# A top-half attention block with routed feed-forward: the end rebuilt, and three orders changed in the loop

**Trace summary.** The page is one execution under the profiler, slowest core; times in us unless marked ns, Lnnn a source line. Parts: engine busy times, 40 slices in busy tenths (PEclk is TensorE's granted clock), DMA queues, the critical chain, the costliest instruction groups (busy, mean ns, idle before and its releaser), DMA issues. The chain is left out here.

```text
span 1373.3 us, 21954 instructions
## 1 busy us (share of the span) xinstructions
PE 944.6 (69%) x6024; PEld 563.4 (41%) x6024; DVE 1135.4 (83%) x3247; ACT 1110.0 (81%) x1676; POOL 737.3 (54%) x2074
## 2 busy tenths in 40 slices
PE   5852266677777777777777777646677777668996
PEld 4630133333443444333334333323333333446675
DVE  2756989999999999999999999799999999945132
ACT  1328899999999999999999999949999999951321
POOL 3005756666666666666666666665666666620100
PEclk9965555655555555555555555556655666658698
DMA  4630111111111111111111111101111113110000
GB/s 131 219 126 9 16 17 17 17 17 17 17 17 17 17 18 17 17 17 17 17 17 17 17 17 16 17 9 18 17 17 17 17 17 70 17 10 1 7 4 12
DMA packets 74137, 37.43 MB, mean 27 GB/s; under 512 B 44660, under 2 KB 67320, under 8 KB 73992
## 3 DMA queue, kind: packets, MB, share of 16 engines
q1 hardware_dynamic: 73992, 35.84, 13.7%
HBM read 27.95 MB, written 7.87 MB: 26 GB/s over the span
## 5 line engine op out<-in xcount | busy, mean ns | idle before, releaser
L680 ACT ACTIVATE signs<-arena,trial 128x1601 int8<-128x1601 f32 x512 | 830.1, 1631 | 41.5 <-POOL trial L586 30.0
L912 PE MATMUL ps<-qst,kst 74*128 74x256 bf16 (+1 forms) x832 | 305.6, 377 | 196.7 <-DVE drop L1479 124.0
L915 PE MATMUL ps<-ident_b,drop 128*128 128x128 bf16 (+1 forms) x1664 | 310.0, 289 | 0.0
L1272 DVE MAX8 cand<-y 128x8 f32<-128x228 f32 (+1 forms) x896 | 279.8, 383 | 10.1
L1452 DVE TENSOR_SCALAR_CACHE_REDUCE arena<-ps,shift 128x1601 f32<-128x1601 f32 x128 | 240.0, 1875 | 20.3 <-PE ps L962 13.7
L691 ACT ACTIVATE arena<-ps 128x512 f32<-128x512 f32 (+1 forms) x448 | 221.0, 562 | 41.2 <-PE ps L915 40.9
L962 PE MATMUL ps<-kst,qst 72*128 72x512 bf16 (+1 forms) x512 | 192.1, 528 | 88.4 <-DVE arena L1452 85.0
L531 POOL TENSOR_SCALAR trial<-sgn,nunit,base 128x1 f32<-128x1 f32 x128 | 89.8, 712 | 302.6 <-ACT signs L680 302.6
L1266 DVE SCALAR_TENSOR_TENSOR y<-arena,trial 128x1601 f32<-128x1601 f32 x128 | 240.9, 1882 | 7.3 <-ACT signs L680 5.1
L915 PEld LDWEIGHTS ps<-ident_b,drop 128*128 128x128 bf16 (+1 forms) x1664 | 225.1, 135 | 40.5
L930 PE MATMUL ps<-arena,V_all 128*9 128x256 f32 (+1 forms) x1664 | 215.1, 608 | 33.8 <-ACT heads_q L706 33.1
(11 more groups left out here) (187 smaller groups left out, 1153.6 us busy)
## 6 DMA issues: line engine op xcount, KB each, us to landing
kst<-k_parts SPq DMA_DIRECT2D x192, 75.0 KB
k_parts<-arena SPq DMA_DIRECT2D x12, 400.2 KB, 4.2
arena<-in_ctxT SPq DMA_DIRECT2D x4, 800.5 KB
arena<-in_ctx SPq DMA_DIRECT2D x4, 768.0 KB
qst<-q_parts SPq DMA_DIRECT2D x192, 12.0 KB
q_parts<-arena SPq DMA_DIRECT2D x36, 64.0 KB, 1.6
qst<-tops SPq DMA_DIRECT2D x128, 0.5 KB
V_all<-in_W SPq DMA_DIRECT2D x1, 1536.0 KB
```

The costliest lines, as they stand in the source:

```text
L680: act.activation(signs[:, k, :], S_at(g, k), ACT.Sign, bias=trial[:, col(t)], scale=-1.0, accum_out=sgn[r % 2][:, col(t)]).then_inc(s_cnt[ ...
L912: pe.matmul(ps_x(x)[0:m, q:q + L], kst[0:3 * PART + 2, n % HR, c * P:c * P + m], qst[0:3 * PART + 2, n % HR, :], start=True, stop=False)
L915: mm = pe.matmul(ps_x(x)[0:m, q + t * P:q + t * P + P], drop[h * QT + t][:, c * P:c * P + m], ident_b[:], start=False, stop=(t == QT - 1))
L1272: dve.max(cand[:, k, 8 * i:8 * i + 8], y[k % 2][:, i * SEG:e])
```

**Starting point.**

| | us |
|---|---|
| median of 3 runs | 1371.95 (1371.55 to 1375.23) |
| the profiled execution | 1375.08 |
| span of its trace | 1373.3 |
| VectorE busy | 1135.4 (83%) |
| ScalarE busy | 1110.0 (81%) |
| TensorE matmul busy | 944.6 (69%) |
| GpSimd busy | 737.3 (54%) |

**Computes.**

```python
x = x + xattn(layernorm(x), ctx, ctx)        # 16 heads of 8
#   scores = Q K^T / sqrt(8); keep the top 800 of 1601; softmax over them; times V; Wo
h = layernorm(x)
e = argmax(h @ Wr.T)                         # one of 8 experts for each token
inter = gelu(h @ W1[e] + b1[e])              # 128 -> 512
y = inter @ Wo + bo + h
x = x + layernorm(y, eps=1e-12) * gamma + beta
```

**Patch.** In the loop: GpSimd computes the secant weights for each half of a group (two tiles) right after that half's step, in place of once for all four; TensorE sums the flags before the value product of the group before; ScalarE copies the second half's value parts after four counts, not after two. At the end: the calls for the last groups and the batches are written out in a new order on each engine; the standard deviations are taken on GpSimd by a power and one Newton step, not by a square root on ScalarE with a reciprocal on VectorE; expert masks use one PSUM bank at a time; the feed-forward output alternates between two banks; the first-layer biases and `picks` lie elsewhere.

```diff
 # GpSimd, loop (g is the group being counted)
-    first_step(g, 0); first_step(g, 1); after_first(g)
-    second_step(g, 0); second_step(g, 1); after_second(g)
+    first_step(g, 0);  after_first(g, 0);  first_step(g, 1);  after_first(g, 1)
+    second_step(g, 0); after_second(g, 0); second_step(g, 1); after_second(g, 1)
     third_step(g, 0); third_step(g, 1); highest(g); judge(g - 1)
-            def weigh(f, stiff):
-                pool.tensor_tensor(i_off[:], f, f, ALU.mult)
+            def weigh(f, k, stiff):              # k: the two columns of the half
+                i = i_off[:, k]
+                pool.tensor_tensor(i, f, f, ALU.mult)
                 ...
 # ScalarE, loop
     counts(0, 0)
-    copy_parts(s - 4, 1)
     counts(0, 1)
+    copy_parts(s - 4, 1)
     counts(1, 0)
-    heads_out(s - 4, 1)
     counts(1, 1)
     exps(0, 3)
+    heads_out(s - 4, 1)
     counts(2, 0)
     ...
 # TensorE, loop
+    marks(s - 3)
     values_of(s - 4, 1)
-    add_parts(s - 4, 1)
-    marks(s - 3)
     exps(0, 3)
+    add_parts(s - 4, 1)
     scores(s, 1)
     ...
```

```diff
 # GpSimd, end
+            def deviation(b, n, eps, done):
+                ...
+                pool.tensor_scalar(var, var, eps, None, ALU.add)
+                pool.tensor_tensor(dev, var, half, ALU.pow)        # half holds -0.5
+                pool.tensor_tensor(new, dev, dev, ALU.mult)
+                pool.tensor_tensor(new, new, var, ALU.mult)
+                pool.tensor_scalar(new, new, -0.5, 1.5, ALU.mult, ALU.add)
+                pool.tensor_tensor(dev, dev, new, ALU.mult).then_inc(done, 1)
+            third_step(g, 0)                     # g = NG - 1, the last group
+            pool.wait_ge(s_st1, B - 1)
+            deviation(0, B - 1, 1e-5, s_sd1)
+            third_step(g, 1)
 # ScalarE, end
-            def deviation(h):
-                act.activation(estd[h], eag[h][:, :, 1], ACT.Sqrt, bias=eps5[:]).then_inc(s_sd1, 1)
-            def last_deviation(h):
-                act.activation(estd[h], eag[h][:, :, 1], ACT.Sqrt, bias=eps12[:]).then_inc(s_sd2, 1)
 # TensorE, end
-    (round NG + 1)  exps(g - 1, ...), choice_T(0..2), then up(0, 0..3) together
-    (round NG + 2)  values_of(g - 1, 1), marks(g), exps(g, ...), values_of(g, 0)
-    (round NG + 3)  values_of(g, 1), then up(1, 0), heads_back(3), up(1, 1), ...
+            marks(g - 1); mask(0, 0); values_of(g - 2, 1); bias(0); add_parts(g - 2, 1)
+            up_pair(0, 0); exps(g - 1, 0, 3); up_pair(0, 1); exps(g - 1, 3, 6)
+            up_pair(0, 2); exps(g - 1, 6, 9); values_of(g - 1, 0); exps(g - 1, 9, 12)
+            ...
+            up_pair(0, 3); values_of(g - 1, 1); mask(1, 0); add_parts(g - 1, 1)
+            marks(g); bias(1); up_pair(1, 0)
+            exps(g, 0, 9); values_of(g, 0); ...; up_pair(1, 1); values_of(g, 1)
+            ...                                  # the rest of batch 1, then 2 and 3
 # VectorE, end
-    (round NG + 1)  fetch(g - 1), verify(g - 1), mask(g - 1, 0..3), norm(0..2)
-                    select(g, 0), candidates(0), choose(0..2), select(g, 1), candidates(1)
-                    tokens(0, 0), select(g, 2), candidates(2), tokens(0, 1), ..., order(g)
+            select(g, 0); choose(0..2); candidates(0); fetch(g - 1)
+            select(g, 1); verify(g - 1); mask(g - 1, 0..3); tokens(0, 0)
+            candidates(1); select(g, 2); tokens(0, 1); candidates(2); select(g, 3)
+            tokens(0, 2); candidates(3); tokens(0, 3); order(g)
+            tokens(1, 0); fetch(g); verify(g); mask(g, 0..3)
```

More of the change, by code:

```diff
@@ L212, in build @@
         assert used[0] <= 2 * G * NK
-        assert NE + (NE + 2) // 3 < KC and NI == 4 * P and B == 4 and 3 * P <= (B - 1) * H * VD
+        assert NE + (NE + 2) // 3 <= KC - 2 and NI == 4 * P and B == 4 and 3 * P <= (B - 1) * H * VD
         def w1_at(e, c):
@@ L218, in w1_at, with b1_at @@
                     V_all[:, NE + e // 3, e % 3 * P:e % 3 * P + P])
+        def b1_at(c):
+            return V_all[0:NE, KC - 2, c * P:c * P + P] if c < 3 else V_all[0:NE, KC - 1, 0:P]
         kfree = kst_flat[:].bitcast(F32)
[L222 to L226, removed]
+        oneT = [kfree[0:NE, b * T:b * T + T] for b in range(B)]
+        used_b = 2 * B * T
         oneT_b = [kst_flat[0:NE, used_b + b * T:used_b + b * T + T] for b in range(B)]
@@ L325, in build, with bank_x, emptied @@
         ps_heads = ps[:, 7, L:L + QT * VD]
+        XL = 2 * XN * (NG - 1)
+        def bank_x(x):
+            return 4 + (x % XB if x < XL else x % (XB - 1))
+        def emptied(x):
+            return max([v + 1 for v in range(max(0, x - 2 * XB), x) if bank_x(v) == bank_x(x)], default=0)
         def ps_x(x):
-            return ps[:, 4 + x % XB, :]
+            return ps[:, bank_x(x), :]
         def ps_bad(g):
             return ps_x(g * 2 * XN)[0:1, 0:G + 1]
-        CHAIN = [0, 1, 2, 6]
-        UP = [0, 4, 0, 4]
+        CHAIN = [0, 1, 2, 4]
+        UP = [0, 2, 0, 2]
         def ps_chain(b):
@@ L468, in _, with first_layer @@
-            for s in range(NG + 4):
-                on = stages(s)
-                if on[5]:
+            def first_layer():
+                sp.wait_ge(s_av, NT // QT // B * (B - 1))
+                sp.dma_start(V_all[:, 0:NE, 0:3 * P], W1[:, :, 0:3 * P].rearrange("e d n -> d e n")).then_inc(s_ew, 16)
+                for e in range(0, NE, 3):
+                    n = min(3, NE - e)
+                    sp.dma_start(V_all[:, NE + e // 3, 0:n * P].rearrange("p (e n) -> p e n", e=n),
+                                 W1[e:e + n, :, 3 * P:].rearrange("e d n -> d e n")).then_inc(s_ew, 16)
+                sp.dma_start(V_all[0:NE, KC - 2, 0:3 * P], b1[:, 0:3 * P]).then_inc(s_ew, 16)
+                sp.dma_start(V_all[0:NE, KC - 1, 0:P], b1[:, 3 * P:]).then_inc(s_ew, 16)
@@ L471, in _ @@
+            for s in range(NG):
+                if s + 1 < NG:
                     stacked(2 * s + 2)
                     stacked(2 * s + 3)
-                if not on[5]:
-                    epilogue_loads(s)
-                if on[1]:
+                else:
+                    first_layer()
+                if s >= 1:
                     highest(s - 1)
-                if s == NG:
-                    sp.wait_ge(s_x, 2 * XN * (NG - 2))
-                    sp.dma_start(picks, picks_in).then_inc(s_epk, 16)
+            sp.wait_ge(s_msk, G * (NG - 2))
@@ new lines, in _ @@
+            for b in range(B):
+                sp.dma_start(xb[b].rearrange("p (n d) -> p n d", n=QT),
+                             x[b * T:b * T + T, :].rearrange("(n p) d -> p n d", p=P)).then_inc(s_ex, 16)
+            sp.dma_start(picks, picks_in).then_inc(s_epk, 16)
+            highest(NG - 1)
+            sp.wait_ge(s_msk, G * (NG - 1))
+            sp.dma_start(wfs, Wf.rearrange("(c p) d -> p c d", p=P)).then_inc(s_wf, 16)
+            sp.wait_ge(s_msk, G * NG)
+            for dst, src in ((bfb, bf), (gab, gamma), (beb, beta)):
+                sp.dma_start(dst, src.rearrange("(a d) -> a d", a=1).broadcast_to([P, D])).then_inc(s_late, 16)
@@ L606, in judge, with shifted @@
                 pool.tensor_tensor(bad[:], early[:], tied[:], ALU.add).then_inc(s_badr, 1)
[L609 to L638, removed]
+            def deviation(b, n, eps, done):
+                var, dev, new, half = (a[:, b:b + n, :] for a in (eag_all[:, :, :, 1], estd_all, enew_all, c_half))
+                pool.tensor_scalar(var, var, eps, None, ALU.add)
+                pool.drain()
+                pool.tensor_tensor(dev, var, half, ALU.pow)
+                pool.drain()
+                pool.tensor_tensor(new, dev, dev, ALU.mult)
+                pool.drain()
+                pool.tensor_tensor(new, new, var, ALU.mult)
+                pool.drain()
+                pool.tensor_scalar(new, new, -0.5, 1.5, ALU.mult, ALU.add)
+                pool.drain()
+                pool.tensor_tensor(dev, dev, new, ALU.mult).then_inc(done, 1)
+            def shifted(h):
                 for dst, src, vec in ((xnb, xn2, bfb), (x1b, x1, beb)):
@@ L642, in _ @@
                                        vec.unsqueeze(1).broadcast_to([P, QT, D]), ALU.add).then_inc(s_ads, 1)
+            pool.wait_ge(s_st0, B)
+            for s in range(1, NG):
+                g = s - 1
+                first_step(g, 0)
+                after_first(g, 0)
+                first_step(g, 1)
+                after_first(g, 1)
+                second_step(g, 0)
+                after_second(g, 0)
+                second_step(g, 1)
+                after_second(g, 1)
+                third_step(g, 0)
+                third_step(g, 1)
+                highest(g)
+                if g >= 1:
+                    judge(g - 1)
+            g = NG - 1
+            first_step(g, 0)
+            after_first(g, 0)
+            first_step(g, 1)
+            after_first(g, 1)
+            second_step(g, 0)
+            after_second(g, 0)
+            second_step(g, 1)
+            after_second(g, 1)
+            pool.wait_ge(s_ex, 16 * B)
```

(285 more changed lines are left out.)

274 lines of the change are left out of this document (100 added, 174 removed).

**Predicted.** The prediction took ScalarE to bound the loop (145.05 of 150 us busy) and TensorE to carry the end. Loop 4 us slower, end 36 us faster: 1372 + 4 - 36 = 1340 us, range 1322 to 1362 us.

**Outcome.** The edit cost 2.5% of the run time.

The changed kernel took 1405.84 us (median of four runs, 1404.27 to 1417.44) against 1373.24 us for the kernel before in the same runs: a ratio of 1.0249, with a 95% interval of 1.0198 to 1.0300. It is slower by 33 us. The profiled execution took 1417.44 us, the longest of the four, so single times from its trace are up to 1% long.

A forecast was written before the change was run, and what follows sets the result against it.

The forecast's parts named there:

- The first half's weights after step one fit into GpSimd's wait for the counts: Loop, GpSimd: the first half's weights after the first step fit into its wait for counts; no time charged.
- Its only charge for the halves: Loop: the third trial comes about 1 us later, so ScalarE's wait for it grows from 0.7 to about 1.2 us.
- the copy of the value parts: Loop, ScalarE: copying the value parts two counts later removes a wait of about 0.4 us a group.
- The estimate of size: Loop, GpSimd: second-step weights take an estimated 2.0 us for two columns, against 2.43 us for four.
- a saving of the smaller power: Loop, GpSimd: what the smaller power saves is subtracted, leaving the third trial about 1 us later.
- flag sums of no account: Loop: flag sums ahead of the values shorten a wait of VectorE, which is not the limit; no gain counted.
- The end: 36 us forecast: End, about 160 us long and carried by TensorE: 36 us gained, after about 2 us given back.
- gaps of 11 us: End, TensorE: gaps of about 11 us can go with the new order.
- 21 us of slow clock: End, TensorE: much of 21 us of slow clock can go; 69 us of matmuls would be about 48 us.
- 2 us for the deviations: End, GpSimd: about 2 us given back for the last deviations.
- The last group's masks: End: the last group, selected without waiting for the experts' masks, has its own masks some 20 us earlier.
- The other side: Whole kernel: third trial 2 us late every group, 64 us in all, end gains 25 us: about 1411 us; slower chance 0.08.

**Why the prediction was wrong.**

**The main cause.** The secant weights by halves cost 72 us: with them undone alone the kernel took 1333.65 us in place of 1405.84 us. They add ten small GpSimd instructions to each group, GpSimd's round of a group no longer fits beside ScalarE's counts, and ScalarE waits for trials: 64.8 us between 300 and 1100 us of the changed trace, 6.0 us with the weights whole. The other parts of the change gain 39 us together. The chain of work that ended last, followed back through the whole trace, says the same: in the changed kernel it runs mostly through GpSimd and the queue of GpSimd (POOLq, here the drains between dependent instructions), in the kernel with the weights whole through VectorE (DVE).

```profile
POOLq 36%; POOL 28%; issue 21%; PE 7%; DVE 4%; ACT 1%; SPq 1%; DVEq 0%; DMA 0%; ACTq 0%
```

```profile
DVE 54%; ACT 11%; PE 11%; issue 10%; DVEq 8%; POOLq 2%; POOL 2%; SPq 1%; DMA 0%; ACTq 0%
```

In one group of the changed trace ScalarE waits three times (in brackets the wait and what ended it):

```profile
648.45 1.63 ACT L734 ACTIVATE signs<-arena,trial 128x1601 int8<-128x1601 f32 x1 [0.52 <-POOL trial L542]
...
655.02 1.63 ACT L734 ACTIVATE signs<-arena,trial 128x1601 int8<-128x1601 f32 x1 [1.71 <-POOL trial L571]
...
665.45 1.63 ACT L734 ACTIVATE signs<-arena,trial 128x1601 int8<-128x1601 f32 x1 [1.20 <-POOL trial L599]
```

0.52, 1.71 and 1.20 us: the first, the second and the third trial come late, 3.4 us in this group.

**The step that failed: "The first half's weights after step one fit into GpSimd's wait for the counts".** The forecast charged nothing for them. Its only charge for the halves was the third trial, 0.5 us a group or 16 us over 32 groups, which with about 13 us for the copy of the value parts makes its loop 4 us longer. With only the second-step weights by halves that charge was not far off: they cost 22.7 us, and ScalarE waited for the third trial and hardly for the others. The first-step halves, put at nothing, cost 49.5 us on top of these and made the first and the second trial late too (they were not run without the second-step ones). In the traces the loop is 60.4 us longer than before, by the medians about 52 us. GpSimd did wait there, 157.3 us between 300 and 1100 us before, but the time was not free. GpSimd in that place of the changed kernel (L542 is `first_step`, the rows after it are a half's weights):

```profile
641.32 3.01 POOL L542 TENSOR_SCALAR trial<-sgn,nunit,base 128x1 f32<-128x1 f32 x2 [1.74 <-ACT signs L734]
644.40 0.19 POOL L548 TENSOR_SCALAR f_off<-sgn 128x2 f32<-128x2 f32 x1
...
645.47 1.45 POOL L532 TENSOR_TENSOR i_off<-i_off,c_neg 128x2 f32<-128x2 f32 x1
647.06 0.83 POOL L534 TENSOR_TENSOR w_off<-f_off,i_off 128x2 f32<-128x2 f32 x1
648.07 0.67 POOL L542 TENSOR_SCALAR trial<-sgn,nunit,base 128x1 f32<-128x1 f32 x2 [0.18 <-issue]
...
649.90 0.72 POOL L532 TENSOR_TENSOR i_off<-i_off,c_neg 128x2 f32<-128x2 f32 x1
650.76 0.20 POOL L534 TENSOR_TENSOR w_off<-f_off,i_off 128x2 f32<-128x2 f32 x1
```

and VectorE (L1369 is `select`, L1578 `mask`, L1551 `evict`, L1375 `candidates`):

```profile
640.29 1.89 DVE L1369 SCALAR_TENSOR_TENSOR y<-arena,trial 128x1601 f32<-128x1601 f32 x1
642.09 2.02 DVE L1578 TENSOR_SCALAR drop<-arena,thr 128x1601 bf16<-128x1601 f32 x2
644.03 1.87 DVE L1551 TENSOR_SCALAR_CACHE_REDUCE arena<-ps,shift 128x1601 f32<-128x1601 f32 x1
...
645.83 2.01 DVE L1578 TENSOR_SCALAR drop<-arena,thr 128x1601 bf16<-128x1601 f32 x2
647.94 2.19 DVE L1375 MAX8 cand<-y 128x8 f32<-128x228 f32 x7
```

The first step's pair of instructions took 3.01 us beside a `select` and the first pair of masks; the pair after it, beside `candidates`, took 0.67 us. The half's power took 1.45 us against 0.72 us for the next half, and the product after it 0.83 against 0.20 us, beside the second pair of masks. Beside `evict`, from 644.03 us, GpSimd ran at its usual pace. So the first half's weights kept GpSimd until 647.89 us. The second half's counts had ended at 644.4 us, and its first step, which in the old order would have started then, began at 648.07 us, 3.6 us late. This order of events is read from traces; no run took the hindrance by `select` and `mask` away. That the wait is not free is shown by a run: ten instructions put there, after the group's flags, with no result that anything reads, cost 58.9 us.

An estimate for the whole loop agrees with this group. GpSimd's round is the length of a group (a 31st of the time from the first to the last first step) less its waits for counts in a group: 1060.5 / 31 - 143.0 / 23.5 = 28.1 us with the weights whole, 1143.9 / 31 - 44.5 / 22 = 34.9 us with the halves, so 6.8 us more. At their usual pace the halves add 3.7 us (twice 2.28 and twice 2.10 us for 2.63 and 2.43 us), which is less than the 6.1 us that it waited; the other 3 us are what stretched instructions have to account for.

The Trainium skill, page "SBUF — State Buffer", section "Who interferes with whom", says that GpSimd shares a port pair with VectorE, that a VectorE instruction with two SBUF inputs contends with GpSimd's reads, that `tensor_scalar` can enter a mode that takes the pair but not in the form that writes out its accumulator, and that the loser blocks for the whole instruction. The rows agree: `select` (two SBUF inputs) and `mask` (`tensor_scalar`) stretch GpSimd's instructions, `evict` (`tensor_scalar` with an accumulator, here with its input in PSUM) doesn't.

**The estimate of size** was right: 2.0 us for the second-step weights of a half, measured 2.10 us. What was mis-sized was the consequence. By its own figures two halves add 1.6 us to the second-step weights (twice 2.0 us for 2.43 us); the prediction made this a delay of 1 us by a saving of the smaller power that the 2.0 us already hold, then a wait longer by only 0.5 us, for which it gives no reason, and put the waits for the first and second trial at nothing. The three waits in the group above are 3.4 us.

**Copying the value parts later, and flag sums of no account.** The copy's wait of 0.4 us a group did vanish. The prediction held that the flag sums only shorten a wait of VectorE, which it said is not the limit. The two orders together gave 18.4 us with the weights whole (1352.01 us with the old orders, 1333.65 us with the new), about 0.6 us a group, and nothing that can be told from noise with the halves (1403.85 against 1405.84 us). So where GpSimd sets the pace, the shorter waits elsewhere returned nothing here; with the weights whole and both new orders VectorE carries most of the chain, and its wait for the flags, 14.4 us from 300 to 1100 us with the old orders, is gone. Which of the two orders gives the 18 us was not tried.

**The end: 36 us forecast, 20.5 us measured** with the rebuilt end alone (1352.01 against 1372.47 us). The direction and the better clock were right (granted 0.84 and 0.92 of full speed from 1220 to 1260 and from 1260 to 1300 us, where the kernel before had 0.69 and 0.70); 36 us was too much. The parts that the prediction names, gaps of 11 us and 21 us of slow clock less 2 us for the deviations, make 30 us at most; the other 6 us have no source. And not all of the 32 us went: these are the two windows of the kernel with the rebuilt end alone (columns as in the windows of the kernel before).

```profile
1220.00:1260.00 40.00, 38.80 (x248) 29.29 (x249) 23.68 (x82) 10.94 (x25) 1.98 (x10) 0.84 0.03 8
1260.00:1300.00 40.00, 36.74 (x243) 27.54 (x243) 6.61 (x17) 12.72 (x26) 7.27 (x14) 0.92 0.03 6
```

TensorE is still idle for 4.5 us of the 80, and by the prediction's own working (busy time less busy time at full clock) about 9 us of slow clock are left, an estimate: 13 to 14 of the 32 us stayed. Three more rows of that kernel say where time may lie. ScalarE's timeline:

```profile
1204.76 1.40 ACT L765 ACTIVATE arena<-ps 128x256 f32<-128x256 f32 x3 [12.66 <-PE ps L1040]
```

ScalarE waits 12.66 us for TensorE's transposes of the normed batches, which now stand ahead of the last group's final counts; the prediction had no term for it. VectorE's timeline:

```profile
1256.16 3.94 DVE L1572 TENSOR_SCALAR drop<-arena,thr 128x1601 bf16<-128x1601 f32 x4 [1.25 <-issue]
...
1336.18 0.60 DVE L1531 TENSOR_SCALAR arena<-arena 128x128 f32<-128x128 f32 x2 [2.57 <-POOL arena L635]
...
1342.99 0.60 DVE L1531 TENSOR_SCALAR arena<-arena 128x128 f32<-128x128 f32 x2 [2.56 <-POOL arena L635]
```

The last group's masks begin at 1256.16 us, 13 us earlier than the 1269.31 us of the kernel before, not 20 us; counted from the last first step (1176.7 and 1183.7 us) it is only 6 us. The last two batches each wait 2.6 us for GpSimd's deviation, 5.1 us together, where the prediction allowed about 2 us. No run isolates these, so they are argued, not shown.

**The other side** was named: a third trial 2 us late in every group with 25 us from the end, 1411 us. The outcome was 5 us from it, but that is partly luck: all three trials were late rather than the third alone, the loop lost about 52 us rather than 64, and the end gave 20.5 us rather than 25. It was given a chance of only 0.08, in line with a sum in which the first step's weights were free.

**What to carry to other kernels.**

An engine's wait is free only if its instructions run there at their usual pace: look at what the neighbouring engines do in that wait and at the same engine's rows beside the same work, before new work is put into it. And a wait can be filled only once: the second-step halves here took most of it before the first-step halves came. When small dependent instructions are split in two, price the whole round of the engine that runs them against the group's time, not only the chain that they seem to delay. And undo one part alone before a mixed change is dropped: here one part hid 39 us of gain behind 72 us of loss.

**What the runs showed of the hardware.**

GpSimd's small instructions cost nearly the same for two columns as for four: 0.19 to 0.25 us for sums and products of either width, 0.71 us for a power of two columns against 1.04 us of four. A half's weights therefore cost 2.10 us and the whole's 2.43 us. An instruction of 0.2 us takes up to 1.9 us when it meets a `select` of VectorE, which itself keeps its duration: 1882 ns mean before, 1885 ns with the halves.
